# GpSimd waits for a landing ahead of every twelfth gather in the output steps, where it waited ahead of every eighth

### What is the reference?

```python
xn = _layernorm(x, axis=-1)
x = x + _L0_gnn_ref(xn, src, dst, edge_weight, L0_gnn_W, L0_gnn_b) \
      + _L0_mix_ref(xn[None], L0_mix_Wqkv, ...)[0]
x = x + _L0_ffn_ref(_layernorm(x, axis=-1)[None], L0_ffn_Wr, ...)[0]

# _L0_gnn_ref
msgs = edge_val[:, None] * X[edge_col]
h = jax.ops.segment_sum(msgs, edge_row, num_segments=N_NODES)
return h @ W.T + b
```

### Which lines change?

BREATHS is the set of columns ahead of which GpSimd waits. Up to column 247 the waits stay 2 * HAND = 12 columns apart. From column 248 (2 * B_FIRST) on they stood 8 apart; now the spacing of 12 from column 132 goes on to the end.

```diff
-        BREATHS = set(range(COLS_A, 2 * B_FIRST, 2 * HAND)) | set(range(2 * B_FIRST, COLS, 8))
+        BREATHS = set(range(COLS_A, COLS, 2 * HAND))
```

### What did one profiled run look like?

How to read it: one execution, slowest core, us unless ns; L and a number is a source line. 1 busy time by engine, 2 the same in 40 slices (tenths; PEclk the granted TensorE clock), 3 DMA queues, 4 the chain that set the end, 5 groups by cost and what they waited for, 6 DMA issues and landing times.

```text
span 947.9 us, 14062 instructions
## 1 busy us (share of the span) xinstructions
PE 781.0 (82%) x4353; PEld 638.3 (67%) x4353; DVE 682.2 (72%) x1939; ACT 415.1 (44%) x1008; POOL 582.3 (61%) x648
## 2 busy tenths in 40 slices
PE   7879868888887788878877877768777777999997
PEld 5649866776776456556655656556655646999997
DVE  8889859999887555445555867668676687666676
ACT  2736755675773133313332323222223326666551
POOL 3847578878887577676666666666666610333453
PEclk9998979999899899989997989989898899999999
DMA  7210033233333333334233333233332311000000
GB/s 244 79 61 2 10 98 88 84 91 88 89 87 100 95 96 113 88 92 121 84 108 89 111 90 113 86 90 113 91 112 86 110 32 56 13 23 24 23 30 31
DMA packets 38994, 76.88 MB, mean 81 GB/s; under 512 B 9811, under 2 KB 22536, under 8 KB 38920
## 3 DMA queue, kind: packets, MB, share of 16 engines
q0 software_dynamic: 21120, 57.70, 20.9%
q1 hardware_dynamic: 17800, 18.29, 6.1%
HBM read 69.48 MB, written 6.48 MB: 80 GB/s over the span
## 4 chain that ended last, share of the span: by engine, by line
PE 42%; DVE 12%; issue 8%; POOL 6%; ACT 2%; DVEq 1%; DMA 0%; POOLq 0%
PE bank L2021 14%; PE bank L1812 10%; DVE X L1301 6%; POOL ARENA L707 6%; PE bank L1863 5%; PE bank L1870 2%; DVE ARENA L1289 2%; PE bank L1937 2%; PE bank L1926 2%; PE bank L1878 1%; PE bank L1770 1%; PE bank L1649 1%; PE bank L1940 1%; DVE ST L1033 1%; DVE KS L1351 1%
## 5 line engine op out<-in xcount | busy, mean ns | idle before, releaser
L707 POOL DMA_INDIRECT ARENA<-xg_rows,ARENA x440 | 424.3, 964 | 197.8 <-issue 121.1
L1812 PE MATMUL bank<-ARENA 128*128 128x256 f32 x880 | 246.6, 420 | 90.2 <-issue 43.9
L1301 DVE TENSOR_TENSOR X<-bank,X 128x256 f32 x440 | 185.3, 421 | 182.2 <-PE bank L1812 167.8
L1812 PEld LDWEIGHTS bank<-ARENA 128*128 128x128 f32 x880 | 171.4, 207 | 141.0 <-issue 57.2
L1289 DVE TENSOR_SCALAR ARENA<-iota,ARENA 128x128 f32<-128x128 f32 x440 | 157.7, 363 | 0.0
L1770 PE MATMUL bank<-OIA,ASA 128*128 128x128 f32 x676 | 93.0, 304 | 16.3 <-issue 6.1
L1770 PEld LDWEIGHTS bank<-OIA,ASA 128*128 128x128 f32 x676 | 91.5, 220 | 19.9 <-issue 18.8
L828 ACT ACTIVATE OIA<-iota,LANE 128x128 f32<-128x128 f32 x286 | 85.9, 389 | 13.9 <-PE bank L1770 13.6
L996 ACT ACTIVATE HF<-bank,FB 128x262 f32<-128x262 f32 (+1 forms) x96 | 46.8, 487 | 42.1 <-PE bank L2021 22.6
L872 ACT ACTIVATE NK<-bank 128x256 f32<-128x256 f32 x25 | 9.6, 383 | 116.3 <-PE bank L1863 116.3
L2021 PE MATMUL bank<-QH,W1L 128*128 128x262 f32 (+1 forms) x192 | 55.9, 291 | 2.3 <-DVE W1L L1548 1.7
(11 more groups left out here) (320 smaller groups left out, 1540.6 us busy)
## 6 DMA issues: line engine op xcount, KB each, us to landing
ARENA<-xg_rows,ARENA POOLq DMA_INDIRECT x440, 2.8
FW1A<-in_exp_w SPq DMA_DIRECT2D x8, 512.0 KB, 3.8
xg_rows<-XGS SPq DMA_DIRECT2D x12, 256.0 KB, 2.1
out<-YO SPq DMA_DIRECT2D x24, 128.0 KB, 1.7
X<-in_x SPq DMA_DIRECT2D x1, 1664.0 KB, 12.4
X<-in_x SPq DMA_DIRECT2D x1, 1536.0 KB, 8.1
FW<-in_exp_w SPq DMA_DIRECT2D x2, 512.0 KB, 4.6
QKVW<-in_qkv_wT SPq DMA_DIRECT2D x1, 768.0 KB
```

The source lines that it names most:

```text
L707: pool.indirect_dma_start(RING[:, at, :], None, xg_dram, bass.IndirectOffsetOnAxis(ap=SIX[:, c:c + 1], axis=0)).then_inc(gathered[at // HA ...
L1301: V.tensor_tensor(xt, pair_bank(pair)[:, half * C:(half + 1) * C], xt, ALU.add).then_inc(x_added, 1)
L1812: ins = T.matmul(pair_bank(pair)[:, u * C:(u + 1) * C], SEL[:, t % 2 * HAND + k, :], RING[:, h * HAND + k, :], start=True, stop=True)
```

### How fast was the old version?

| | us |
|---|---|
| median of 3 runs | 953.44 (951.49 to 954.23) |
| the profiled execution | 949.6 |
| its span | 947.9 |
| TensorE busy | 781.0 |
| VectorE busy | 682.2 |
| GpSimd busy | 582.3 |
| ScalarE busy | 415.1 |
| the 440 gathers, busy | 424.3 |

### What did the forecast say?

The prediction took GpSimd's stream of gathers to bound the changed stretch. Eight fewer waits at 1.75 us each give 14 us, less about 1 us for TensorE's chain: 940.5 us, range 936.5 to 947.

### Did it help?

The edit saved 1.5% of the run time.

With the wait ahead of every twelfth gather the kernel takes 937.88 us (median of 4 runs, 936.53 to 943.63), against 953.84 us before (4 runs, 951.49 to 955.65). The ratio is 0.9849 with a 95% interval of 0.9815 to 0.9883: 1.2 to 1.9% less time, or 11 to 18 us. The profiled execution took 936.53 us, its span is 934.8 us.

The account below looks back on a forecast made before the run.

Parts of the forecast that it names:

- GpSimd sets the pace: In the changed stretch, 176 gathers keep GpSimd busy 167.6 us and idle 93.0 us; every microsecond it loses is lost to the stage.
- A wait costs some 1.75 us: On GpSimd's stream, a gather behind a wait starts 2.0 us after the one ahead ends, another 0.30 us after.
- Eight waits are 14 us: Over the last 192 gathers, 24 waits become 16, taking 8 x 1.75 = 14 us off GpSimd's stream.
- TensorE and VectorE can follow, with about 1 us lost to TensorE's chain: In output steps both must follow by 0.9 us a step; nearly all comes back, less about 1 us.
- The way to the other side: Longer gather runs slow gathers or landings and TensorE stalls; some 4 us on top, ending at 957 us; chance of slower 0.09.
- the allowance: Less than about 1 us of the gain lost where TensorE waits for its own chain instead.

### Why was the prediction right?

The main cause of the gain is that in the output steps, where the change acts, GpSimd's stream of gathers sets the pace, and that each wait for a landing stops that stream for some 1.8 us. The change takes out eight of 24 such waits, and the kernel went from 953.84 to 937.88 us. With the waits taken out altogether it took 908.88 us, and with eight more than before 966.34 us. From 24 waits to none and from 24 to 32 the stretch of the last 200 gathers moves by 1.76 and 1.74 us a wait; the changed kernel lies 2.5 us above that line. The forecast of 940.5 us came within 2.6 us of the median, which is closer than the spread of the runs (936.53 to 943.63 us) could promise.

- *GpSimd sets the pace.* This was read from its idle time for ring slots (the 18 buffers that the gathers fill and TensorE's matmuls free again), 0.6 us in 258 us: it never had to wait for those who use the rows. It held. With the waits gone only 1.2 us of GpSimd's idle time, four ordinary gaps of 0.3 us, stood against ring slots, and it issued a gather every 1.25 to 1.26 us until the last. That TensorE's idle time with no releaser shown was waiting for rows also held: with the waits gone it fell from 34.7 to 2.6 us in that stretch.
- *A wait costs some 1.75 us.* This was the idle time of 2.0 us ahead of a gather behind a wait, less the 0.30 us that stand ahead of any other. It held, as the 1.74 and 1.76 us show; in the changed kernel the mean wait was somewhat dearer, 2.18 less 0.30 us. The Trainium skill, in "Perfetto Trace Analysis", section "DMA Instruction — SWDGE (GPSIMD)", states that the shown end of a DMA issued by GpSimd is when its descriptors are made, and not when the data has moved. The trace agrees: a gather is shown as 0.95 us and its landing comes 2.8 us after its issue (median), so a wait that directly follows shows the rest, some 1.9 us, as idle time, most of the 2.0 us seen.
- *Eight waits are 14 us.* In the profiled execution the stretch from column 240 to the last gather shrank by 11.6 us; between the medians the kernel gained 16.0 us, with an interval of 11 to 18 us. The 14 us lie inside it. The shortfall in the trace is on GpSimd itself: its idle time in these waits fell by 15.3 us (50.2 to 34.9), or 12.9 us net of the ordinary gaps that stand in their place, and the gathers took 1.2 us more in sum. Two of the waits that stayed took 3.0 us where most took 2.0 to 2.1. Both come a few us after SyncE had issued a load of 512 KB of expert weights; that the loads delay those landings was not tried, and they can't be the whole cause: in the kernel with 16 waits placed inside the groups of six rows that TensorE takes at once, the longest wait of all, 3.83 us, began some 40 us after the last such load was issued. The cause of the long waits stays open.
- *TensorE and VectorE can follow, with about 1 us lost to TensorE's chain.* They followed: TensorE's idle time ahead of the selection matmuls fell by 12.8 us, from 48.1 to 35.3 us, in a stretch that became 11.6 us shorter, while its busy time stayed (224.0 and 223.0 us). The 1 us can't be told from the spread of the runs, and TensorE's wait for ScalarE ahead of its transposes rose by 1.9 us only, from 14.9 to 16.8 us. Nothing shows that the allowance was needed: GpSimd had no wait for a ring slot beyond its ordinary gaps, the time behind the last gather did not grow (185.3 us before, 184.1 us after), and even with all waits gone the chain of TensorE, VectorE and ScalarE did not become the pace.
- *The way to the other side*, longer runs of gathers slowing the gathers or their landings, did not occur. In a run of 200 gathers without a wait between them the mean gather took 0.959 us, against 0.956 before, and the median landing stayed at 2.8 us.

A rival reading is that the gain came from the places of the waits, as the new ones all stand where TensorE waits for six rows at once. It is ruled out as the main cause: with 24 waits moved to such places the kernel took 950.69 us (ratio 0.9995 to the kernel before, 0.9966 to 1.0025), and with 16 waits at other places 939.94 us (0.9893). Whether the places give a few tenths of a per cent beside the number is open.

### What carries over to other kernels?

Look for an engine that waits for nobody while the others wait for its work: where it idles only for waits written into its own stream, it is the candidate for the pace, and those waits can be priced one by one, as idle time ahead of the instruction behind the wait less the idle time ahead of any other. Then ask of the engines behind it whether their idle time per step is larger than what the step would lose; here TensorE's was several times that, and the computed 14 us came back within the noise (11.6 us in the traces, 16.0 us between the medians). Where a count can be varied over a range (0, 16, 24, 32 waits) at the cost of one line, the slope tells more than one comparison.

### What did the runs show of the hardware?

With no waits left TensorE's own work got shorter too, though GpSimd and not TensorE set the pace. In the last 200 gathers its busy time fell from 224.0 to 205.7 us, its mean selection matmul from 427 to 393 ns, and the mean granted clock rose from 0.91 to 0.97. The stretch in the kernel before and in the one without waits (columns: us, busy time and instructions of TensorE, of its weight loads, VectorE, ScalarE and GpSimd, then granted clock, DMA share, GB/s):

```profile
468.83:762.64 293.81, 224.00 (x964) 172.94 (x962) 202.72 (x738) 87.08 (x152) 190.35 (x199) 0.91 0.34 100
```

```profile
471.11:722.60 251.49, 205.72 (x966) 161.08 (x964) 200.95 (x737) 87.56 (x154) 190.88 (x199) 0.97 0.40 117
```

Stretches of 2 us in the kernel before (columns: us, TensorE busy and instructions, granted clock, DMA share, GB/s):

```profile
602.00:604.00 2.00, 0.00 (x0) 0.93 0.38 117
604.00:606.00 2.00, 1.74 (x4) 0.50 0.36 100
...
626.00:628.00 2.00, 0.63 (x4) 0.90 0.32 82
628.00:630.00 2.00, 0.00 (x0) 0.50 0.40 121
630.00:632.00 2.00, 1.76 (x4) 0.50 0.35 92
632.00:634.00 2.00, 2.00 (x6) 0.50 0.34 105
```

and in the kernel without waits:

```profile
602.00:604.00 2.00, 2.00 (x11) 1.00 0.41 111
604.00:606.00 2.00, 2.00 (x11) 1.00 0.27 86
...
626.00:628.00 2.00, 0.47 (x5) 1.00 0.46 131
628.00:630.00 2.00, 2.00 (x12) 1.00 0.36 90
```

Before, TensorE stood idle at 602 and at 628 us, ahead of these two matmul groups:

```profile
604.26 2.05 PE L1812 MATMUL bank<-ARENA 128*128 128x256 f32 x4 [2.74 <-issue]
...
630.24 3.75 PE L1812 MATMUL bank<-ARENA 128*128 128x256 f32 x8 [3.16 <-issue]
```

The profile names no releaser for either, but each starts 2.8 us after GpSimd issued the last of the six gathers that TensorE waits for at once (601.50 and 627.49 us), as long as a landing takes: TensorE waited for rows. The clock fell to 0.50, which is the lower of its two levels, 1.2 GHz, and the matmuls after the wait ran at it: 4 and 6 instructions in 2 us, where the kernel without waits did 11 and 12 at 1.00 (2.4 GHz). The Trainium skill, in "TensorE: Matmul & The Clock Gate", section "HAM oscillation — how this bites in real kernels", tells of the same thing in a matmul kernel: waits for a DMA between bursts of matmuls let the array fall back to half its rate again and again. The trace agrees, with 0.50 behind both waits. For the change itself this did not matter: with 16 waits the mean granted clock of the stretch was 0.91, as before.

Also not expected: an unbroken run of 200 indirect gathers of 128 rows of 1 KB kept one pace, 0.95 us and 0.30 us between them for nearly all (251.5 us for 199 intervals; the longest gather took 2.05 us), while 512 KB loads of another queue ran beside it.
